# A depthwise convolution in a Trainium2 feed-forward block: three scaled copies out of PSUM by ScalarE, summed by VectorE over pairs of chunks

## The chip, the cores and the metric

The kernel runs on the 8 NeuronCores of one Trainium2 chip, one batch element per core, with no exchange between cores. Five engines per core have queues of their own and meet only through semaphores: PE (TensorE, matmuls), ACT (ScalarE), DVE (VectorE), POOL (GpSimd) and SP (which only issues DMAs). The metric is the device time of the slowest core in microseconds (us).

## The reference

Each core gets x of 4096 tokens x 1024 features. A gated linear recurrence with layer norms before and behind it gives a new x. The feed-forward block behind it is what this case is about:

```
xq  = round(layernorm(x) * 127 / max|.|) ...          # per token, 8 bit
h   = xq @ w1q.T                                        # 1024 -> 4096 hidden channels, ternary weights
h   = conv1d(h over time, conv_w (4096,1,3)) + conv_b   # depthwise, 3 taps per channel, zero padding
h   = silu(h)
out = x + layernorm(quant8(h) @ w2q.T)                  # 4096 -> 1024, per-token scale of h
```

With hidden channels on the partitions, the convolution of one channel is a sum of three time-shifted copies of its row, each times a number of that channel, plus a bias.

## The kernel before

The program has two parts. The first runs the recurrence and the first half of the weight preparation. The second (the loop `for n in range(NW + 32 + LAG + 8)`, lines 913 to 998) is the feed-forward block. It works on 8 frames of 512 tokens. A frame has 32 chunks of 128 hidden channels, so there are NW = 256 chunks n, each 128 x 512. One pass of the loop is one step n:

- `w1_mm(n)`: 8 matmuls into one of the two PSUM banks `bankW1[n % 2]`. It waits for `a_ev[n - 2]`, the instruction that last reads that bank.
- `w2_mm(m)` with m = n - 38: 8 matmuls of the second product, on a frame that is complete. They begin at n = 38, so in steps 0 to 37 PE has the first product alone. They read `h4`, a ring of NH4 chunks.
- `evac(n)` on ACT (line 678) copies the bank to `hp`, a ring of 8 chunks with two extra columns in front. `tap1(n - 1)` on ACT (695) makes the middle tap from `hp`. On DVE `conv0` (702) writes the first tap with the bias to `h4`, `conv2` (709) adds the third, `conv1` (714) adds the middle one. `silu` (721) runs on ACT over a pair of chunks, in odd steps.
- `restore` and `save` on POOL (684, 690) carry the last two columns of every chunk from one frame to the next, for four chunks at a time. Their product is read by `conv0` and `tap1`.
- `minmax` (729), `absmax_comb` (738, 740), `absmax_T`, `scales`, `bcast` find the scale per token once a frame is complete; `quant_mul` (782) and `quant_rnd` (788) on DVE quantize what `w2_mm` of the next step reads.

Every eight steps the queues also hold the input quantization of later tokens (ACT 413, 433, 450; DVE 408, 438) and the end of one group of 128 tokens: DVE `fin_stats` (829 to 832), six small POOL instructions `fin_chain` (846 to 852), ACT `fin_apply` (858) and a POOL addition (862). In steps 0 to 30 the rest of the weight preparation runs beside the first frame: POOL rounds a block of w2 (line 503), ACT takes its sign (508) in the next step.

Each engine works through its queue strictly in the order in which this loop emits instructions. The places touched by the change are `evac`, `tap1`, `conv0`, `conv2`, `conv1`, `restore`, `save`, `last_hidden` and the size of the ring.

Of the kernel before, what the change touches and what calls it, by code (L numbers as in the profile page):

```python
# [8 lines left out]
BF16 = mybir.dt.bfloat16  # L9
# [13 lines left out]
NF = 8  # L23
NXS = 11
NH4 = 72
# [52 lines left out]
def build_program():  # L78
# [79 lines left out]
    hp = sb("hp", 8 * 514, BF16)  # L158
    hs = sb("hs", 2 * 32 * 2, BF16)
    bt = [sb("bt%d" % k, 512, BF16) for k in range(3)]  # L160
# [17 lines left out]
    with st_:  # L178
# [7 lines left out]
        hp3 = hp.ap().rearrange("p (b t) -> p b t", b=8)  # L186
        hs4 = hs.ap().rearrange("p (f c t) -> p f c t", f=2, c=32)
# [461 lines left out]
        g_re, g_sv = Z(NW // 4), Z(NW // 4)  # L649
# [7 lines left out]
        g_z = G(lambda e: e.memset(hs4[:, 1, :, :], 0.0))  # L657
# [19 lines left out]
        def evac(n):  # L677
            a_ev[n] = A(lambda e: e.activation(hp3[:, n % 8, 2:514], bankW1[n % 2], AF.Identity),  # L678
                        *((v_stt[n - 8], a_bt[n - 8], g_sv[n // 4 - 2]) if n >= 8 else ()), p_w1[n])

        def restore(s):

            f, c, b = s // 8, 4 * (s % 8), 4 * (s % 2)
            g_re[s] = G(lambda e: e.tensor_copy(hp3[:, b:b + 4, 0:2], hs4[:, (f + 1) % 2, c:c + 4, :]),
                        *((v_stt[4 * s - 5], a_bt[4 * s - 5]) if s >= 2 else ()),
                        g_sv[s - 8] if f else g_z)

        def save(s):
# [184 lines left out]
        def last_hidden():  # L873
            cw3 = cwt.ap().rearrange("p (c j) -> p c j", j=3)
            h0, h1 = hs4[:, (NF - 1) % 2, :, 0], hs4[:, (NF - 1) % 2, :, 1]
            X0, X1 = hx[:, 0:32], hx[:, 32:64]
            t0 = V(lambda e: e.tensor_tensor(X0, h0, cw3[:, :, 0], OP.mult), g_sv[NW // 4 - 1])
# [35 lines left out]
        for n in range(NW + 32 + LAG + 8):  # L913
            m = n - 32 - LAG
            f1, s1 = n // 32, n % 32
            if n < NW and n % 4 == 0:
                restore(n // 4)
# [12 lines left out]
            if 0 <= n - 1 < NW:  # L930
                tap1(n - 1)
# [29 lines left out]
            if cv is not None:  # L961
                conv0(cv)
# [113 lines left out]
```

How the kernel before makes its waits and increments, by code:

```python
    def wait(self, en, *toks):  # L46
        for s, v in self.fresh(en, toks):
            self.q[en].append(lambda e, S, s=s, v=v: e.wait_ge(S[s], v))
# [1 line left out]
    def op(self, en, f, *toks, inc=True, attach=True):  # L50
        need = self.fresh(en, toks)
        on = need.pop() if need and attach and en != "t" else None
        for s, v in need:
            self.q[en].append(lambda e, S, s=s, v=v: e.wait_ge(S[s], v))
        sem = self.OWN[en] if inc else None
        if inc:
            self.cnt[sem] = self.cnt.get(sem, 0) + 1
        def emit(e, S):
            i = f(e)
            if on:
                i = i.wait_op(S[on[0]], on[1], "sem-ge")
            if sem:
                i.then_inc(S[sem], 1)
        self.q[en].append(emit)
        return (sem, self.cnt[sem]) if inc else None
# [1 line left out]
    def dma(self, en, out, in_, sem, *toks):  # L68
        self.wait(en, *toks, (sem, self.cnt.get(sem, 0)))
        self.cnt[sem] = self.cnt.get(sem, 0) + 16
        self.q[en].append(lambda e, S: e.dma_start(out=out, in_=in_).then_inc(S[sem], 16))
        return (sem, self.cnt[sem])
```

## Time and profile before

| | |
|---|---|
| median of 3 runs | 1407.6 us (1367.35 to 1545.26) |
| profiled execution | 1376.43 us; slowest core's span 1374.9 us, the other cores 1363.6 to 1373.4 us |
| busy, share of the span | PE 87%, DVE 81%, ACT 59%, POOL 35% |
| first frame alone, steps 0 to 37 | 381 to 498 us |
| both products together | 498 to 1275 us |
| second product alone and the end | 1275 to 1375 us |

A share of busy time is a mean over stages that have different limits, so it is read here by stage: which engine is full in a stretch, and what the others wait for. The granted TensorE clock is shown by the profile as a fraction of full speed. An instruction's duration reaches from its start to its end; on ACT and DVE the next one can start a little before the end of the one in front.

### The profile page before, as it was taken

The page shows a single profiled execution, that of the slowest core. Times are in us where ns is not written, and L with a number is a line of the kernel's source. Part 1 is how long each engine was busy: PE and PEld are TensorE (multiplying, and loading weights), DVE is VectorE, ACT ScalarE, POOL GpSimd, SP SyncE. Part 2 cuts the span into 40 slices and gives each one's busy share as a digit, 9 for nine tenths or more (in the row PEclk, how much of TensorE's full clock was granted, in tenths as well). Part 3 has the DMA queues.
Part 4 walks back from the last instruction along what each step waited for, and adds up shares of the span by engine and source line. Part 5 has one row for each costly group of instructions (what it writes and reads, how often), then busy time and mean ns, then how long its engine had stood idle before and what let it go on. Part 6 is the DMA issues. An engine that isn't in the chain of part 4 may idle for free.

```text
span 1374.9 us, 18804 instructions; the slowest of 8 cores (1363.6 to 1374.9 us)
## 1 busy us (share of the span) xinstructions
PE 1197.2 (87%) x6188; PEld 613.1 (45%) x6188; DVE 1119.1 (81%) x2303; ACT 812.5 (59%) x1093; POOL 477.0 (35%) x696
## 2 busy tenths in 40 slices
PE   0565778887477799999999999999999999999897
PEld 0454556665222234444444444444444444444342
DVE  1277788887679987899999999999999999988741
ACT  1785566565289955656666666665666666555101
POOL 2134465654257512223322233222332223221333
PEclk9988887777678778999999999999999999999999
DMA  9997688876265400211121111211111100100020
GB/s 191 335 322 258 204 260 262 256 245 211 82 210 161 167 25 18 79 59 47 47 77 58 50 47 47 77 62 46 46 60 65 62 31 31 58 35 31 31 92 32
DMA packets 42116, 153.86 MB, mean 112 GB/s; under 512 B 5028, under 2 KB 5028, under 8 KB 41764
## 3 DMA queue, kind: packets, MB, share of 16 engines
q1 hardware_dynamic: 41588, 150.03, 33.4%
q0 software_dynamic: 432, 2.62, 1.2%
q8 instruction: 51, 0.84, 0.3%
q14 instruction: 45, 0.37, 0.1%
HBM read 121.70 MB, written 33.55 MB: 113 GB/s over the span
## 4 chain that ended last, share of the span: by engine, by line
PE 69%; DVE 14%; ACT 7%; DMA 5%; issue 2%; POOL 1%; SPq 0%; POOLq 0%; ACTq 0%; DVEq 0%
PE pF L799 32%; PE pO L672 28%; PE pF L329 4%; DMA stg<-w1T 4%; PE pO L375 2%; DVE hsc L359 2%; DVE xs L396 2%; ACT w2q L508 2%; ACT bt L695 1%; DVE ch L362 1%; DVE ysb L364 1%; ACT hp L678 1%; DMA xs<-x 1%; PE pF L904 1%; DVE sm L383 1%
## 5 line engine op out<-in xcount | busy, mean ns | idle before, releaser
L672 PE MATMUL pO<-xqT,w1q 128*128 128x512 bf16 x2048 | 503.5, 391 | 29.3 <-ACT hp L678 20.3
L799 PE MATMUL pF<-w2q,h 128*128 128x512 fp8e4 x2048 | 484.5, 383 | 1.3 <-DVE h L788 1.3
L672 PEld LDWEIGHTS pO<-xqT,w1q 128*128 128x128 fp8e4 x2048 | 201.6, 100 | 286.1 <-issue 94.9
L678 ACT ACTIVATE hp<-pO 128x512 bf16<-128x512 f32 x256 | 152.6, 596 | 272.0 <-PE pO L672 271.7
L799 PEld LDWEIGHTS pF<-w2q,h 128*128 128x128 bf16 x2048 | 201.5, 99 | 244.4 <-issue 18.6
L709 DVE SCALAR_TENSOR_TENSOR h<-hp,cwt,h 128x512 bf16<-128x512 bf16 x256 | 234.9, 917 | 0.7
L695 ACT ACTIVATE bt<-hp,cwt 128x512 bf16<-128x512 bf16 x256 | 184.6, 721 | 6.2 <-ACT hp L678 0.4
L721 ACT ACTIVATE h<-h 128x1024 bf16<-128x1024 bf16 x128 | 135.0, 1055 | 47.3 <-DVE h L714 45.3
L846 POOL TENSOR_SCALAR sm<-sm 128x1 f32<-128x1 f32 (+1 forms) x33 | 16.9, 513 | 371.1 <-DVE sm L832 371.1
L714 DVE TENSOR_TENSOR h<-h,bt 128x512 bf16<-128x512 bf16 x256 | 119.1, 465 | 16.2 <-ACT bt L695 3.5
L702 DVE TENSOR_SCALAR h<-hp,cwt,cbt 128x512 bf16<-128x512 bf16 x256 | 108.7, 425 | 21.0 <-ACT hp L678 20.9
L782 DVE TENSOR_TENSOR h<-h,bc 128x512 bf16<-128x512 bf16 x256 | 116.1, 453 | 0.0
L862 POOL TENSOR_TENSOR yev<-yev,x2r 128x1024 f32<-128x1024 f32 (+1 forms) x33 | 79.2, 2400 | 67.6 <-ACT yev L858 67.6
L375 PE MATMUL pO<-woutT_b,ysb 128*128 128x512 bf16 x128 | 45.2, 490 | 62.5 <-DVE xs L396 60.0
L858 ACT ACTIVATE yev<-pF,sm 128x1024 f32<-128x1024 f32 (+1 forms) x33 | 39.7, 1203 | 78.6 <-POOL sm L852 78.6
L729 DVE TENSOR_TENSOR accN<-accN,h 128x1024 bf16<-128x1024 bf16 x120 | 83.8, 698 | 0.0
L329 PE MATMUL pF<-selh,wsoT_b 128*128 128x256 bf16 x512 | 80.8, 334 | 2.6 <-ACT selh L322 2.5
L729 DVE TENSOR_TENSOR accP<-accP,h 128x1024 bf16<-128x1024 bf16 x120 | 82.2, 685 | 0.0
L517 ACT ACTIVATE junk<-stg 128x1024 bf16<-128x1024 f32 x64 | 67.1, 1049 | 16.0 <-DMA stg<-w1T 14.3
L788 DVE TENSOR_SCALAR h<-h 128x512 bf16<-128x512 bf16 x256 | 73.9, 289 | 1.2
L690 POOL COPY hs<-hp 128x8 bf16<-128x8 bf16 x64 | 17.7, 276 | 161.2 <-ACT hp L678 161.2
L329 PEld LDWEIGHTS pF<-selh,wsoT_b 128*128 128x128 bf16 x512 | 61.2, 121 | 19.6 <-issue 3.3
(139 smaller groups left out, 1442.3 us busy)
## 6 DMA issues: line engine op xcount, KB each, us to landing
stg<-w1T SPq DMA_DIRECT2D x64, 512.0 KB, 13.0
xs<-x SPq DMA_DIRECT2D x32, 512.0 KB, 10.1
stg<-w2T SPq DMA_DIRECT2D x32, 512.0 KB, 8.6
x2c<-xs SPq DMA_DIRECT2D x32, 512.0 KB, 8.5
stgC<-w2T SPq DMA_DIRECT2D x32, 512.0 KB, 6.2
x2r<-x2c SPq DMA_DIRECT2D x31, 512.0 KB, 4.0
out<-yev SPq DMA_DIRECT2D x31, 512.0 KB, 2.9
x2q<-x2c SPq DMA_DIRECT2D x28, 512.0 KB, 3.3
```

The costliest lines, as they stand in the source:

```text
L329: t = P(lambda e, gi_=gi_, m=m, k=k: e.matmul(pF[:, at + 256 * gi_:at + 256 * (gi_ + 1)], wsoT[:, 1024 * k + 128 * m:1024 * k + 128 * (m + ...
L672: p_w1[n] = P(lambda e, k=k: e.matmul(bankW1[n % 2], w1q[:, HD * k + 128 * c:HD * k + 128 * (c + 1)], xT[:, :, k, :], start=(k == 0), stop ...
L678: a_ev[n] = A(lambda e: e.activation(hp3[:, n % 8, 2:514], bankW1[n % 2], AF.Identity), *((v_stt[n - 8], a_bt[n - 8], g_sv[n // 4 - 2]) if ...
L695: a_bt[n] = A(lambda e: e.activation(bt[n % 3][:, :], hp3[:, n % 8, 1:513], AF.Identity, scale=cwt[:, 3 * c + 1:3 * c + 2]), v_cv[n - 3] i ...
L702: v_ts[n] = V(lambda e: e.tensor_scalar(H_, hp3[:, n % 8, 0:512], cwt[:, 3 * c:3 * c + 1], cbt[:, c:c + 1], OP.mult, OP.add), p_w2[32 * (o ...
L709: v_stt[n] = V(lambda e: e.scalar_tensor_tensor(H_, hp3[:, n % 8, 2:514], cwt[:, 3 * c + 2:3 * c + 3], H_, OP.mult, OP.add), v_ts[n])
L714: v_cv[n] = V(lambda e: e.tensor_tensor(H_, H_, bt[n % 3][:, :], OP.add), v_stt[n], a_bt[n])
L721: a_si[n] = a_si[n - 1] = A(lambda e: e.activation(pair(n), pair(n), AF.Silu), v_cv[n])
L729: t = V(lambda e: e.tensor_tensor(acc[:, :], acc[:, :], pair(n), o), mm_tok[which], a_si[n])
L782: q_tok[m] = V(lambda e: e.tensor_tensor(piece(m), piece(m), bc2[f % 2][:, 128 * g:128 * (g + 1)].unsqueeze(1).to_broadcast([128, 4, 128]) ...
L799: p_w2[m] = P(lambda e, c=c, jj=jj: e.matmul(pb[:, 512 * jj:512 * (jj + 1)], h43[:, ring(32 * f + c), 128 * g:128 * (g + 1)], w2q[:, D * c ...
L862: g_fo[Gx] = G(lambda e: e.tensor_tensor(Y[0:np_, :], Y[0:np_, :], X2[0:np_, 0:D], OP.add), x2_ld[Gx], a_fa[Gx])
```

## The change

Line numbers in this section are those of the changed kernel for `L681` and the like in its listings. The convolution's three multiplications all move to ACT. For each chunk ACT reads the PSUM bank three times: times tap 0 into `tp[..., 0, 2:514]` (681), times tap 1 plus bias into `tp[..., 1, 1:513]` (685), times tap 2 straight into the ring `h4` (688). The shift in time lies in the column at which a copy is written. DVE then adds over a pair of chunks, 128 x 1024: `conv_first` (706) adds the first copy, `conv_mid` (712) the middle one, and both stand in even steps only. `tp` has room for three pairs. `restore` and `save` move the already scaled columns of both copies, for two chunks at a time, so there are 128 of each and not 64, and the first copy of a pair waits for its `restore`. The bank is free after the third copy. `last_hidden` adds two saved columns and needs no multiplication. The ring `h4` shrinks from 72 to 68 chunks.

```diff
         def evac(n):
-            a_ev[n] = A(lambda e: e.activation(hp3[:, n % 8, 2:514], bankW1[n % 2], AF.Identity),
-                        *((v_stt[n - 8], a_bt[n - 8], g_sv[n // 4 - 2]) if n >= 8 else ()), p_w1[n])
+            c, k = n % 32, tp5[:, n // 2 % 3, n % 2, :, :]
+            H_, old = h43[:, ring(n), :], n - NH4
+            A(lambda e: e.activation(k[:, 0, 2:514], bankW1[n % 2], AF.Identity,
+                                     scale=cwt[:, 3 * c:3 * c + 1]),
+              g_re[n // 2], v_cv[n - 6] if n >= 6 else None, g_sv[n // 2 - 3] if n >= 6 else None,
+              p_w1[n])
+            a_tp[n] = A(lambda e: e.activation(k[:, 1, 1:513], bankW1[n % 2], AF.Identity,
+                                               scale=cwt[:, 3 * c + 1:3 * c + 2],
+                                               bias=cbt[:, c:c + 1]))
+            a_ev[n] = A(lambda e: e.activation(H_, bankW1[n % 2], AF.Identity,
+                                               scale=cwt[:, 3 * c + 2:3 * c + 3]),
+                        p_w2[32 * (old // 32) + 24 + (old % 32) // 4] if old >= 0 else None)
...
         def restore(s):
...
+            f, c = s // 16, 2 * (s % 16)
+            g_re[s] = G(lambda e: e.tensor_copy(tp5[:, s % 3, :, :, 0:2], hs5[:, (f + 1) % 2, c:c + 2, :, :]),
+                        v_cv[2 * s - 5] if s >= 3 else g_z2,
+                        g_sv[s - 3] if s >= 3 else None, g_sv[s - 16] if f else g_z)
...
         def save(s):
...
+            f, c = s // 16, 2 * (s % 16)
+            g_sv[s] = G(lambda e: e.tensor_copy(hs5[:, f % 2, c:c + 2, :, :], tp5[:, s % 3, :, :, 512:514]),
+                        g_re[s - 16] if f else None, a_tp[2 * s + 1])
...
-            a_bt[n] = A(lambda e: e.activation(bt[n % 3][:, :], hp3[:, n % 8, 1:513], AF.Identity,
...
-            v_ts[n] = V(lambda e: e.tensor_scalar(H_, hp3[:, n % 8, 0:512], cwt[:, 3 * c:3 * c + 1],
-                                                  cbt[:, c:c + 1], OP.mult, OP.add),
...
-            v_stt[n] = V(lambda e: e.scalar_tensor_tensor(
-                H_, hp3[:, n % 8, 2:514], cwt[:, 3 * c + 2:3 * c + 3], H_, OP.mult, OP.add), v_ts[n])
...
-            v_cv[n] = V(lambda e: e.tensor_tensor(H_, H_, bt[n % 3][:, :], OP.add),
-                        v_stt[n], a_bt[n])
+        def conv_first(n):
+            p3 = pair(n).rearrange("p (c t) -> p c t", c=2)
+            v_ad[n] = V(lambda e: e.tensor_tensor(p3, p3, tp5[:, n // 2 % 3, :, 0, 0:512], OP.add),
+                        g_re[n // 2], a_ev[n])
+        def conv_mid(n):
+            p3 = pair(n).rearrange("p (c t) -> p c t", c=2)
+            v_cv[n] = v_cv[n - 1] = V(
+                lambda e: e.tensor_tensor(p3, p3, tp5[:, n // 2 % 3, :, 1, 0:512], OP.add), v_ad[n])
```

ACT's queue in the first frame, over two steps, before (`hp` is the copy of the bank, `bt` the middle tap, `kw` a rounded block of w2):

```order
L508 ACTIVATE w2q<-kw_66,consts 128x1024 [waits gp]
L695 ACTIVATE bt_112<-hp,cwt 128x512 [waits ac]
L678 ACTIVATE hp<-pO 128x512 [waits pe]
L508 ACTIVATE w2q<-kw_67,consts 128x1024 [waits gp]
L695 ACTIVATE bt_110<-hp,cwt 128x512 [waits ac,gp]
L721 ACTIVATE h_106<-h_106 128x1024 [waits dv]
L678 ACTIVATE hp<-pO 128x512 [waits pe]
```

The same place in the changed kernel:

```order
L507 ACTIVATE w2q<-kw_66,consts 128x1024 [waits gp]
L681 ACTIVATE tp<-pO,cwt 128x512 [waits gp,pe]
L685 ACTIVATE tp<-pO,cbt,cwt 128x512
L688 ACTIVATE h_106<-pO,cwt 128x512
L507 ACTIVATE w2q<-kw_67,consts 128x1024
L718 ACTIVATE h_106<-h_106 128x1024 [waits dv]
L681 ACTIVATE tp<-pO,cwt 128x512 [waits pe]
L685 ACTIVATE tp<-pO,cbt,cwt 128x512
L688 ACTIVATE h_106<-pO,cwt 128x512
```

Between two signs there now stand three reads of the bank where one copy and one tap stood; the first copy of every even chunk waits for POOL (`gp`).

POOL's queue around `fin_chain`, in the stage with both products, before (`hs` holds the saved columns):

```order
L690 COPY hs<-hp 128x8 [waits ac]
L684 COPY hp<-hs 128x4x2 [waits dv]
L846 TENSOR_SCALAR sm<-sm 128x1 [waits dv]
L848 TENSOR_SCALAR sm<-sm 128x1 [waits gp]
L849 TENSOR_TENSOR sm<-sm,consts 128x1 [waits gp]
L850 TENSOR_SCALAR sm<-sm 128x1 [waits gp]
L851 TENSOR_SCALAR sm<-sm,meanS 128x1 [waits gp]
L852 TENSOR_SCALAR sm<-sm 128x1 [waits gp]
L690 COPY hs<-hp 128x8 [waits ac]
L684 COPY hp<-hs 128x4x2
L862 TENSOR_TENSOR yev_126<-yev_126,x2r_128 128x1024 [waits x2l1,ac]
```

And in the changed kernel:

```order
L701 COPY hs<-tp 128x8 [waits ac]
L695 COPY tp<-hs 128x4x2 [waits dv]
L701 COPY hs<-tp 128x8 [waits ac]
L695 COPY tp<-hs 128x4x2 [waits dv]
L843 TENSOR_SCALAR sm<-sm 128x1 [waits dv]
L845 TENSOR_SCALAR sm<-sm 128x1 [waits gp]
L846 TENSOR_TENSOR sm<-sm,consts 128x1 [waits gp]
L847 TENSOR_SCALAR sm<-sm 128x1 [waits gp]
L848 TENSOR_SCALAR sm<-sm,meanS 128x1 [waits gp]
L849 TENSOR_SCALAR sm<-sm 128x1 [waits gp]
L701 COPY hs<-tp 128x8 [waits ac]
L695 COPY tp<-hs 128x4x2
```

A `save` and a `restore` stand behind the six small instructions as before, but twice as many stand in the queue in all, and ACT's first copy now waits for the `restore`.

DVE's queue over the two steps in front of `fin_stats`, before:

```order
L702 TENSOR_SCALAR h_106<-hp,cwt,cbt 128x512 [waits gp,ac]
L788 TENSOR_SCALAR h_106<-h_106 128x4x128 [waits dv]
L709 SCALAR_TENSOR_TENSOR h_106<-hp,cwt,h_106 128x512 [waits dv]
L714 TENSOR_TENSOR h_106<-h_106,bt_112 128x512 [waits dv,ac]
L782 TENSOR_TENSOR h_106<-h_106,bc_0_116 128x4x128
L702 TENSOR_SCALAR h_106<-hp,cwt,cbt 128x512 [waits ac]
L729 TENSOR_TENSOR accP<-accP,h_106 128x1024
L788 TENSOR_SCALAR h_106<-h_106 128x4x128 [waits dv]
L709 SCALAR_TENSOR_TENSOR h_106<-hp,cwt,h_106 128x512 [waits dv]
L729 TENSOR_TENSOR accN<-accN,h_106 128x1024
L714 TENSOR_TENSOR h_106<-h_106,bt_110 128x512 [waits dv,ac]
L829 BN_STATS sm<-pF 128x6 [waits pe]
```

And in the changed kernel:

```order
L785 TENSOR_SCALAR h_106<-h_106 128x4x128 [waits dv]
L779 TENSOR_TENSOR h_106<-h_106,bc_0_113 128x4x128
L706 TENSOR_TENSOR h_106<-h_106,tp 128x1024 [waits gp,ac]
L726 TENSOR_TENSOR accP<-accP,h_106 128x1024
L785 TENSOR_SCALAR h_106<-h_106 128x4x128 [waits dv]
L712 TENSOR_TENSOR h_106<-h_106,tp 128x1024 [waits dv]
L726 TENSOR_TENSOR accN<-accN,h_106 128x1024
L826 BN_STATS sm<-pF 128x6 [waits pe]
```

Six instructions per pair have become two, and all that is left of the convolution on DVE has two tensors as inputs.

## Rows read from the trace of the kernel before

**Rows 1.** Busy time by stretch, core 5: engines in us, then granted clock, DMA share, GB/s.
```profile
460.00:480.00 20.00, 15.23 (x61) 5.74 (x61) 18.40 (x34) 19.97 (x28) 9.89 (x10) 0.81 0.31 97
500.00:520.00 20.00, 20.00 (x78) 8.27 (x76) 16.09 (x39) 11.01 (x16) 2.85 (x4) 0.81 0.00 0
540.00:560.00 20.00, 20.00 (x86) 8.72 (x85) 16.09 (x35) 12.66 (x18) 4.74 (x5) 0.91 0.22 67
600.00:700.00 100.00, 100.00 (x489) 46.63 (x488) 93.43 (x208) 65.03 (x90) 28.43 (x44) 1.00 0.19 64
```

**Rows 2.** The same view, core 0, in the stretch after the first frame.
```profile
500.00:520.00 20.00, 20.00 (x95) 9.01 (x94) 18.53 (x46) 14.00 (x21) 1.91 (x6) 1.00 0.04 8
```

**Rows 3.** Chain of waits, 370 to 520 us: start, length, what.
```profile
462.20 0.61 ACT bt L695
462.81 0.48 ACT hp L678
463.30 1.04 ACT w2q L508
...
464.95 0.95 ACT h L721
...
478.37 0.49 ACT hp L678
...
498.48 2.10 PE pF L799 x8
```

**Rows 4.** ACT by line and shape, 384 to 479 us: busy, mean ns, idle before.
```profile
L508 ACT ACTIVATE w2q<-kw,consts 128x1024 fp8e4<-128x1024 f32 x31 | 35.6, 1150 | 0.0
L695 ACT ACTIVATE bt<-hp,cwt 128x512 bf16<-128x512 bf16 x32 | 23.1, 721 | 0.0
L678 ACT ACTIVATE hp<-pO 128x512 bf16<-128x512 f32 x32 | 18.9, 590 | 25.9 <-PE pO L672 25.9
L721 ACT ACTIVATE h<-h 128x1024 bf16<-128x1024 bf16 x15 | 15.8, 1054 | 1.0 <-DVE h L714 1.0
```

**Rows 5.** All engines by line and shape, 600 to 1300 us, same columns.
```profile
L672 PE MATMUL pO<-xqT,w1q 128*128 128x512 bf16 x1528 | 361.0, 379 | 0.0
L709 DVE SCALAR_TENSOR_TENSOR h<-hp,cwt,h 128x512 bf16<-128x512 bf16 x192 | 176.6, 920 | 0.0
L678 ACT ACTIVATE hp<-pO 128x512 bf16<-128x512 f32 x191 | 114.1, 597 | 207.0 <-PE pO L672 206.6
L729 DVE TENSOR_TENSOR accP<-accP,h 128x1024 bf16<-128x1024 bf16 x91 | 62.3, 685 | 0.0
L858 ACT ACTIVATE yev<-pF,sm 128x1024 f32<-128x1024 f32 x25 | 30.1, 1203 | 0.4 <-POOL sm L852 0.4
L450 ACT ACTIVATE xqT<-pT 128x1024 bf16<-128x1024 bf16 x20 | 20.4, 1019 | 0.0
```

**Rows 6.** Timeline, 700 to 732 us: start, length, engine, line.
```profile
706.82 0.55 POOL L846 TENSOR_SCALAR sm<-sm 128x1 f32<-128x1 f32 x1 [11.27 <-DVE sm L832]
710.35 1.89 PE L672 MATMUL pO<-xqT,w1q 128*128 128x512 bf16 x8
710.49 0.24 POOL L690 COPY hs<-hp 128x8 bf16<-128x8 bf16 x1
713.80 1.89 PE L672 MATMUL pO<-xqT,w1q 128*128 128x512 bf16 x8
714.06 2.42 POOL L862 TENSOR_TENSOR yev<-yev,x2r 128x1024 f32<-128x1024 f32 x1 [2.67 <-ACT yev L858]
714.19 2.84 DVE L709 SCALAR_TENSOR_TENSOR h<-hp,cwt,h 128x512 bf16<-128x512 bf16 x1
```

**Rows 7.** Timeline, 400 to 425 us, two roundings by POOL.
```profile
402.31 3.52 POOL L503 TENSOR_SCALAR kw<-stgC,wcons,consts 128x1024 f32<-128x1024 f32 x2 [2.90 <-DMA stgC<-w2T]
```

**Rows 8.** Chain of waits at the end, 1230 to 1375 us.
```profile
1274.71 0.61 ACT hp L678
1287.77 0.54 PE pT L746 x4
```

More of the change, by code:

```diff
@@ L24 @@
 NXS = 11
-NH4 = 72
+NH4 = 68
 LAG = 6
@@ L157, in build_program @@
     xqT = [xqT0, sb("xqT1", 4096, BF16)]
-    hp = sb("hp", 8 * 514, BF16)
-    hs = sb("hs", 2 * 32 * 2, BF16)
-    bt = [sb("bt%d" % k, 512, BF16) for k in range(3)]
+    tp = sb("tp", 3 * 2 * 2 * 514, BF16)
+    hs = sb("hs", 2 * 32 * 2 * 2, BF16)
     accP = sb("accP", 1024, BF16)
@@ L648, in build_program @@
                                                          Z(NW), Z(NW), Z(NW))
-        g_re, g_sv = Z(NW // 4), Z(NW // 4)
+        g_re, g_sv = Z(NW // 2), Z(NW // 2)
+        a_tp, v_ad = Z(NW), Z(NW)
         v_q, p_w2 = Z(NW), Z(NW)
@@ L655, in build_program @@
         pairW2 = [pF[:, 0:1024], pF[:, 1024:2048]]
-        g_z = G(lambda e: e.memset(hs4[:, 1, :, :], 0.0))
+        g_z = G(lambda e: e.memset(hs5[:, 1, :, :, :], 0.0))
+        g_z2 = G(lambda e: e.memset(tp5[:, :, :, 1, 513:514], 0.0))
         def ring(n):
@@ L873, in last_hidden @@
         def last_hidden():
[L874 to L877, printed above, removed]
-            t1 = V(lambda e: e.tensor_tensor(X1, h1, cw3[:, :, 1], OP.mult))
-            t0 = V(lambda e: e.tensor_tensor(X0, X0, cbt[:, :], OP.add), t0)
-            t0 = V(lambda e: e.tensor_tensor(X0, X0, X1, OP.add), t0, t1)
+            h0, h1 = [hs5[:, (NF - 1) % 2, :, k, 0] for k in range(2)]
+            X0 = hx[:, 0:32]
+            t0 = V(lambda e: e.tensor_tensor(X0, h0, h1, OP.add), g_sv[NW // 2 - 1])
             t0 = A(lambda e: e.activation(X0, X0, AF.Silu), t0)
@@ L915, in build_program @@
             f1, s1 = n // 32, n % 32
-            if n < NW and n % 4 == 0:
-                restore(n // 4)
+            if n < NW and n % 2 == 0:
+                restore(n // 2)
             if n < NW:
@@ L954, in build_program @@
                               p_w1[32 * (gq // 4 - 2) + 31] if gq >= 8 else None)
-            cv = n - 1 if 0 <= n - 1 < NW else None
+            cv = n - 1 if n % 2 == 0 and 0 <= n - 1 < NW else None
             mq = m + 1 if 0 <= m + 1 < NW else None
@@ L961, in build_program @@
             if cv is not None:
-                conv0(cv)
+                conv_first(cv)
             if mx is not None:
@@ L967, in build_program @@
             if cv is not None:
-                conv2(cv)
+                conv_mid(cv)
             if mx is not None:
                 minmax(mx, 1)
-            if cv is not None:
-                conv1(cv)
             if s1 == 2 and 1 <= f1 <= NF:
@@ L984, in build_program @@
                     load_x2(Gx)
-            if n < NW and n % 4 == 3:
-                save(n // 4)
+            if n < NW and n % 2 == 1:
+                save(n // 2)
             if m >= 8 and m % 8 == 0 and m // 8 - 1 < NG:
```

26 lines of the change are left out of this document (2 added, 24 removed).

## The prediction, made before the changed kernel had run

> **What bounds the kernel now.** I read the busy time by stretch first, then the chain of waits in the stretch that PE does not fill, then the instruction groups for prices, then the timeline for the order inside eight steps.
>
> The busy times divide the feed-forward block in two. In the first frame ACT is full (19.97 of 20 us) while PE works 15.2; from 500 us on PE is full in every stretch shown, and ACT has 65.0 of 100 us and DVE 93.4 [rows 1]. The chain of waits says the same of the first frame: it runs along ACT, sign, tap, silu, copy, with no step of another engine between them [rows 3]. From 384 to 479 us ACT runs 32 copies, 32 taps, 31 signs and 15 silus, and waited 1.0 us in all, for DVE [rows 4]. So **ACT sets the pace of the first 32 chunks, and PE that of everything behind them**: with both products a chunk takes 13.80 - 10.35 = 3.45 us [rows 6], or 3.53 with all that comes between (1528 matmuls are 191 chunks, from 600 to 1274.7 us) [rows 5, 8]. In the 674.7 us PE's matmuls of the first product waited 0.0 [rows 5].
>
> Durations must not be added up on ACT. In the chain, a copy takes 0.48 us and a tap 0.61 until the next one starts, although they last 0.59 and 0.72 [rows 3, 4]; sign and silu take 1.04 and 0.95 against 1.15 and 1.05. The next instruction starts about 0.11 before the end of the one in front, whatever the operation.
>
> **The change, part by part.**
>
> *ACT, price of a copy.* The trace has no copy out of PSUM with a scale from memory at this size. What a scale or bias operand costs is seen at 1024 columns: out of PSUM, 1019 ns without one and 1203 with two (though one writes bf16 and the other f32), 92 each [rows 5]; from SBUF, silu without one 1054, sign with one 1150, 96 [rows 4]. So I take 597 + 92 = 689 ns for the copies with a scale and 781 for the one with scale and bias. Less 0.11 each, the three hold ACT for 0.58 + 0.67 + 0.58 = 1.83 us, where copy and tap held it for 0.48 + 0.61 = 1.09: **0.74 us more per chunk**. The lower bound is that these operands cost nothing out of PSUM: 3 x 0.48 - 1.09 = 0.35. The upper bound is that nothing overlaps any more: 2 x 689 + 781 - 597 - 721 = 841 ns.
>
> *First frame.* Chunks 0 to 30 lie whole on the full engine: 31 x 0.74 = 22.9 us. The 1.0 us of waits for DVE goes, since what DVE does per pair gets shorter: 21.9 us. Behind the copy of chunk 31, which starts at 478.4, the old path is 20.1 us until the second product starts at 498.5 [rows 3]. I walked the new order with the same prices: three copies 1.9; then copies of 32, silu of 30 and 31, copies of 33 (1.83 + 0.95 + 1.83); then on DVE the adds and the minimum and maximum of that pair and the combination, some 4 us; then transposes, scales, the broadcast behind chunk 36, two more first products. It comes out at 20 us as well, because ACT got slower by about as much as DVE got faster. I take 0, give or take 2. **Sum for this stage: +22 us.** The lower price gives 31 x 0.35 = 11, the upper 31 x 0.84 + 2 = 28.
>
> *Both products.* PE is full, so ACT's new work costs nothing as long as a bank is released in time. The first product of chunk n + 2 starts 5.2 us after that of n has ended (two chunks of 3.45 less its own 1.73); three copies take 1.9, so ACT may run 3.3 us late. On average it keeps up: 28.3 chunks in 100 us, at 0.74 each on top of the 65.0, make 86 of 100, and 89 at the upper price. If that cover goes, each us that ACT is late beyond it is a us of PE.
>
> *POOL.* The 64 more saves and 64 more restores (0.24 us for a save [rows 6]) are hidden by POOL's low load, 28 of 100 us [rows 1]. But the copy of every even chunk now waits for one. Once in eight steps the six small instructions stand in front: 706.82 to 710.49, 3.7 us [rows 6], and then a save and a restore, 0.7 together. They begin when DVE has finished its statistics. By the new order that is about 6.1 us after the first product of the chunk with remainder 5 has ended, which puts the restore at 10.6 us, and the chunk that needs it has its product ready at 10.8. Even 3 us later would be inside the 3.3.
>
> *DVE.* For each pair six instructions of 512 columns go, the two dearest at 920 ns each, and two additions of 128 x 1024 come, nearest row 685 ns [rows 5]. Nothing is gained where PE is full. If the gap between their rows of 512 columns made them twice as slow, DVE would still be under its old load.
>
> *Contention.* One row speaks against additions with two tensors: beside POOL's addition of 2.42 us, which had begun 0.13 us before, a DVE instruction lasted 2.84 us where 0.92 is the mean [rows 5, 6]. In the first frame POOL's roundings of 1.76 us (3.52 for two) [rows 7] come once a step. Between the last copy of a pair and its silu ACT has a sign, three copies and a sign, 1.04 + 1.83 + 1.04 = 3.9 us, and DVE needs about 2.0 of that for add, maximum, add. One hold of 1.8 fits in, so I cost this at nothing. The Trainium skill, "SBUF — State Buffer", section "Who interferes with whom", says that a DVE instruction with two SBUF inputs contends with a GpSimd instruction that reads SBUF, and that the holder keeps the port for its whole instruction; the stretched row agrees. By that rule both remaining additions of each pair can be held, and the sum would be that of the third rival below.
>
> *The rest.* The first part of the program is untouched. SP's queue is the same. The ring of 68 chunks reuses a chunk only after second products that PE, in its own order, has already run, so it adds no wait. At the end, from the last copy at 1274.7 to the transposes at 1287.8 [rows 8], ACT needs 1.2 us more for three copies in place of one (1.83 against 0.61), and DVE saves a multiplication of 920 ns [rows 5] and three tiny instructions: 0, give or take 2.
>
> **Sum:** the profiled execution took 1376.4 us; with 21.9 for the first frame and 0 for both other stages that is **1398 us**, 1.6% more. The median of the runs shown, 1407.6, stands 31 above that execution, and the fastest 9 below.
>
> **The rivals.**
>
> *A. The forecast:* only the first frame and the end get longer, 1398 (1390 to 1406). For it: ACT is full there, and PE waits for nothing elsewhere. Chance 0.50.
>
> *B. ACT becomes the bound with both products: slower.* The place is ACT's first copy of an even chunk behind POOL's `fin_chain`. At the upper price ACT works 89 of 100 us, 25.1 of the 28.2 us of eight chunks. If the 3.7 + 0.7 us on POOL are then waited out in full, that is 29.5. The excess of 1.3 us comes 218 / 8 = 27 times, 35 us: 1433. It decides from the point where ACT's waits in eight chunks pass 28.2 less its work, 3.1 us. For it: one queue now holds copies, silus, quantization and the group's end, and POOL between two of its instructions. Against it: at my price 3.9 us are free, and the POOL instructions lie mostly beside ACT's copies. Half of that excess gives 1415. Chance 0.22.
>
> *C. The first frame grows by less: not slower.* Operands are free out of PSUM: +11, 1387. Or the clock gives some back: core 5 ran the stretch behind the first frame at a granted clock of 0.81, up to about 550 us (0.91 from 540 to 560), and core 0 at 1.00 in the same stretch with the same work [rows 1, 2]. PE worked 15.2 of 20 us in the frame before it on core 5 [rows 1], and a longer frame makes it less dense. At full clock 8 matmuls take 1.73 (half of 3.45) where the chain shows 2.10 [rows 3, 6], so the 50 us of that stretch would lose 8 or 9: 1390. Both together are 1379. Chance 0.17.
>
> *D. DVE's additions are held by POOL in the first frame: slower.* Two holds in one pair make DVE's path 2.0 + 3.5 = 5.5 us against ACT's 3.9, so 1.6 us for each of 15 pairs, 24 us on top: 1422. It decides from two holds per pair on. Against it: such waits were 1.0 us in all before [rows 4], when DVE ran six instructions per pair with two or one tensor inputs. Chance 0.08.
>
> *E. Something that no row here shows,* such as additions without the speed of the 685 ns row and slow enough to be the bound: 0.03.
>
> **How the numbers follow.** The time is A's, 1398. The range reaches from C with both gains, 1379, to B's full excess, 1433. Two per cent, about what a measurement of this kernel can tell from no change, is 27.5 us, so the line lies at 1404. A lies across it: 0.38 within, 0.12 above. C is within. B and D are above but for 0.03. Faster by 2% would need time from a stretch that PE fills: 0.03. So same is about 0.56, slower 0.41.
>
> **What would show it.** In the changed profile: three rows of about 690, 780 and 690 ns on the bank; ACT full until about 500 us; the second product starting near 520 instead of 498; 3.45 us per chunk from there; PE without a wait for the third copy. B would show as PE idle behind ACT after 540 us, with ACT waiting for POOL's restore. D would show as silu waiting for DVE in the first frame. C would show as copies near 600 ns. If the second product starts before 505, my price of the first frame is wrong.

## The result and the profile after

The changed kernel takes **1389.8 us** at the median of nine runs, and the kernel before, on the same chip, 1370.1 at the median of ten. Five of these nineteen runs lie far above the others of their kernel (1407.6 to 1545.3 us), and the ratio leaves them out. It is **1.016, with a 95% interval of 1.0147 to 1.0174**, from means of 1390.0 and 1368.1 us: 21.9 us, or 1.6%, slower.

To see where the time went I took four moments of each core from the traces: the first copy out of a bank, the first copy of chunk 31, the first matmul of the second product, and the last matmul of the first product (the start of each). Medians over the eight cores, in us:

| stretch | before | after | difference | predicted |
|---|---|---|---|---|
| first frame: first copy of chunk 0 to that of chunk 31 | 93.9 | 114.65 | +20.75 | +21.9 |
| from there to the second product | 19.6 | 18.85 | -0.75 | 0 |
| both products | 766.9 (cores 4 and 5: 776) | 767.7 | +0.8 | 0 |
| last matmul of the first product to the end | 100.65 | 101.65 | +1.0 | 0 |

So the loss is in the stage, and nearly of the size, that the sum gave. The four differences add up to 21.8 us. The same stretches as in [rows 1, 2], core 0 after (busy time of PE, PE's weight loads, DVE, ACT and POOL in us, then granted clock, DMA share, GB/s; line numbers here and below are those of the kernel that ran):

```profile
460.00:480.00 20.00, 11.81 (x44) 4.27 (x45) 9.20 (x14) 20.00 (x29) 10.29 (x12) 0.91 0.71 215
500.00:520.00 20.00, 14.42 (x78) 6.64 (x76) 13.73 (x29) 18.09 (x28) 2.36 (x10) 1.00 0.16 62
600.00:700.00 100.00, 99.92 (x495) 46.84 (x493) 73.08 (x152) 81.00 (x117) 27.04 (x62) 1.00 0.14 48
```

ACT, the fourth engine number, is full in the first frame as before, while DVE's share there is now 9.2 of 20, where it was 18.4 [rows 1]. With both products DVE has 73 of 100 instead of 93, ACT 81 instead of 65, and PE is as full as it was. The chain of waits at the end of the first frame (start, length, what) answers to [rows 3]:

```profile
490.77 1.03 ACT w2q L507
491.80 0.95 ACT h L718
493.32 0.67 ACT tp L685
...
518.47 1.89 PE pF L796 x8
```

It is still ACT, ACT, ACT, with the copy that carries a bias at 0.67 us, and the second product starts at 518.5 where it started at 498.5. From 384 to 499 us ACT's rows show no idle time at all behind its first copy, so neither PE nor POOL nor a bank kept it waiting there. The prices, by line and shape from 600 to 1300 us (busy, mean ns, idle before), beside [rows 5]:

```profile
L796 PE MATMUL pF<-w2q,h 128*128 128x512 fp8e4 x1581 | 373.4, 379 | 2.3 <-DVE h L785 2.3
L673 PE MATMUL pO<-xqT,w1q 128*128 128x512 bf16 x1552 | 366.6, 379 | 0.0
L685 ACT ACTIVATE tp<-pO,cbt,cwt 128x512 bf16<-128x512 f32 x195 | 152.5, 782 | 0.0
L688 ACT ACTIVATE h<-pO,cwt 128x512 bf16<-128x512 f32 x195 | 135.6, 695 | 0.0
L681 ACT ACTIVATE tp<-pO,cwt 128x512 bf16<-128x512 f32 x195 | 134.6, 690 | 110.4 <-PE pO L673 99.3 <-POOL tp L695 10.0
L706 DVE TENSOR_TENSOR h<-h,tp 128x1024 bf16<-128x1024 bf16 x98 | 67.7, 690 | 127.8 <-ACT h L688 126.5
```

Three copies of 690, 782 and 695 ns, where 689, 781 and 689 were forecast; additions at 690, where 685 was. PE's first product waits 0.0 there, and ACT waits for PE far more than for POOL's restore.

### The profile page after: what moved, and what is told of

It reads as the page before. It is cut to its first block, busy times and chain, and to the rows that moved or that the text cites. A ratio compares the mean times of both kernels' runs of the same rounds, so it can differ in the third digit from the quotient of the medians.

```text
span 1388.2 us, 18540 instructions; the slowest of 8 cores (1385.8 to 1388.2 us)
## 1 busy us (share of the span) xinstructions
PE 1181.0 (85%) x6188; PEld 608.3 (44%) x6188; DVE 908.3 (65%) x1788; ACT 973.0 (70%) x1349; POOL 453.7 (33%) x825
## 4 chain that ended last, share of the span: by engine, by line
PE 65%; DVE 15%; ACT 11%; DMA 5%; issue 2%; POOL 1%; SPq 0%; POOLq 0%; ACTq 0%; DVEq 0%
PE pF L796 30%; PE pO L673 26%; PE pF L328 4%; DMA stg<-w1T 3%; PE pO L374 2%; ACT tp L681 2%; ACT tp L685 2%; DVE hsc L358 2%; ACT w2q L507 2%; DVE xs L395 2%; ACT h L688 2%; DVE ch L361 1%; DVE ysb L363 1%; ACT h L718 1%; DMA xs<-x 1%
## 5 line engine op out<-in xcount | busy, mean ns | idle before, releaser
L673 PE MATMUL pO<-xqT,w1q 128*128 128x512 bf16 x2048 | 491.6, 384 | 57.1 <-ACT h L688 47.1
L681 ACT ACTIVATE tp<-pO,cwt 128x512 bf16<-128x512 f32 x256 | 185.7, 725 | 146.1 <-PE pO L673 134.9
L685 ACT ACTIVATE tp<-pO,cbt,cwt 128x512 bf16<-128x512 f32 x256 | 209.5, 818 | 0.0
L706 DVE TENSOR_TENSOR h<-h,tp 128x1024 bf16<-128x1024 bf16 x128 | 88.3, 690 | 183.4 <-ACT h L688 181.9
L688 ACT ACTIVATE h<-pO,cwt 128x512 bf16<-128x512 f32 x256 | 187.3, 731 | 0.0
L718 ACT ACTIVATE h<-h 128x1024 bf16<-128x1024 bf16 x128 | 141.0, 1102 | 31.7 <-DVE h L712 31.6
L701 POOL COPY hs<-tp 128x8 bf16<-128x8 bf16 x128 | 32.0, 250 | 341.4 <-ACT tp L685 330.3
L779 DVE TENSOR_TENSOR h<-h,bc 128x512 bf16<-128x512 bf16 x256 | 141.9, 554 | 0.0
L712 DVE TENSOR_TENSOR h<-h,tp 128x1024 bf16<-128x1024 bf16 x128 | 87.5, 683 | 0.0
L437 DVE TENSOR_SCALAR xqmB<-kqB,sm 128x1024 bf16<-128x1024 f32 x28 | 21.0, 751 | 88.2 <-ACT kqB L432 88.2
L287 PE MATMUL pT<-identb,xn 128*128 128x128 bf16 x256 | 27.3, 271 | 49.9 <-ACT xn L280 49.9
```

What stands on the lines that cost most here:

```text
L673: p_w1[n] = P(lambda e, k=k: e.matmul(bankW1[n % 2], w1q[:, HD * k + 128 * c:HD * k + 128 * (c + 1)], xT[:, :, k, :], start=(k == 0), stop ...
L681: A(lambda e: e.activation(k[:, 0, 2:514], bankW1[n % 2], AF.Identity, scale=cwt[:, 3 * c:3 * c + 1]), g_re[n // 2], v_cv[n - 6] if n >= 6 ...
L685: a_tp[n] = A(lambda e: e.activation(k[:, 1, 1:513], bankW1[n % 2], AF.Identity, scale=cwt[:, 3 * c + 1:3 * c + 2], bias=cbt[:, c:c + 1]))
L688: a_ev[n] = A(lambda e: e.activation(H_, bankW1[n % 2], AF.Identity, scale=cwt[:, 3 * c + 2:3 * c + 3]), p_w2[32 * (old // 32) + 24 + (old ...
L706: v_ad[n] = V(lambda e: e.tensor_tensor(p3, p3, tp5[:, n // 2 % 3, :, 0, 0:512], OP.add), g_re[n // 2], a_ev[n])
L712: lambda e: e.tensor_tensor(p3, p3, tp5[:, n // 2 % 3, :, 1, 0:512], OP.add), v_ad[n])
```

## The experiments

**My theory:** the whole loss is ACT's three copies in the first frame, the only stage where ACT's queue sets the pace; what DVE saves is worth nothing there, and nothing where PE is full. **Rivals:** part of the loss comes from the stage with both products (ACT or POOL's restore a little late in every group of eight chunks), or from the hand-over of banks rather than from the price of a copy. Ratios below are to the kernel before, on the same chip, with 95% intervals; the first frame is measured from the first copy of chunk 0 to that of chunk 31, the stage with both products as in the table, both as medians over the cores.

### The first frame as before, all else as changed

```diff
+            if 0 <= n - 1 < 32:
+                tap1(n - 1)
...
-            if n < NW:
+            if n < 32:
+                evac_f0(n)
+            elif n < NW:
                 evac(n)
```

`evac_f0`, `tap1`, `conv0`, `conv2` and `conv1` are the old copy, tap and DVE instructions, for chunks 0 to 31 alone.

> The first frame (32 chunks) runs the convolution of the kernel before, the other seven frames that of the changed kernel. Theory 1 (the whole loss lies in the first frame, where ACT is full): about 1370, within 4 us of the kernel before; the second product starts near 499 us and not near 518. Theory 2 (part of the loss is PE waiting for ACT or POOL while both products run): it stays above the kernel before by what those frames lose, 10 us or more.

Measured: ratio 1.0014 (0.9989 to 1.004), the first frame 93.85 us, both products 767.7 except on two cores. With the old first frame the loss is gone: what the new pipeline costs in the other seven frames (the 0.8 us of the table, on the other six cores) does not show in the time. It gains nothing there either, with 20 of 100 us taken off DVE, so DVE's relief brings no time while PE is full. Whether the new order needs a part of that relief is another question, asked below.

### The copies without their operands

```diff
-            A(lambda e: e.activation(k[:, 0, 2:514], bankW1[n % 2], AF.Identity,
-                                     scale=cwt[:, 3 * c:3 * c + 1]),
+            A(lambda e: e.activation(k[:, 0, 2:514], bankW1[n % 2], AF.Identity),
```

The same for the other two copies, bias included. Taps and bias are left out of the computation; the copies' number, size and places are unchanged.

> The three copies are made without scale and bias operands (the taps and the bias are left out of the computation). Theory 1 with the price of the prediction (92 to 96 ns per operand, four operands per chunk): 0.37 us less per chunk in the first frame, 31 x 0.37 = 11.5, so about 1378, and nothing from the other frames. If operands cost nothing: 1390. If ACT also bounds the other frames: more than 20 us less.

Measured: ratio 1.0041 (1.0022 to 1.0061); the first frame 103.1 us. From 600 to 1300 us the copies have these rows:

```profile
L685 ACT ACTIVATE h<-pO 128x512 bf16<-128x512 f32 x192 | 117.1, 610 | 0.0
L681 ACT ACTIVATE tp<-pO 128x512 bf16<-128x512 f32 x192 | 115.2, 600 | 171.6 <-PE pO L673 156.0 <-POOL tp L691 15.0
L684 ACT ACTIVATE tp<-pO 128x512 bf16<-128x512 f32 x192 | 115.2, 600 | 0.0
```

600, 600 and 610 ns against 690, 782 and 695: 85 to 91 for each operand, 0.36 us per chunk, 11.1 us in 31 chunks, and 11.55 is what the first frame lost. The stage with both products lost 1.6 us too, where nothing was expected; I did not follow that up. The Trainium skill, "ScalarE: Activation LUTs", section "What ACT_TABLE_LOAD costs", gives about 93 ns for each such operand; the trace agrees. So of the 20.75 us some 11.5 are operands, and the other 9.2 are the third read: 31 x (3 x 0.49 - 1.09) is 11.8, of which 1.0 is paid by the old frame's waits for DVE [rows 4]; the rest of the gap I did not separate.

### The signs on DVE

In the first frame ACT also finishes the rounding of the second weight matrix (`sign`, about one block per chunk). Here DVE does it with two operations on 128 x 1024, a clamp and a subtraction.

```diff
+            def sign_v():
+                t1 = V(lambda e: e.tensor_scalar(kf[:, :], kf[:, :], RC + 1.0, RC - 1.0, OP.min, OP.max), t)
+                kw_free[r] = V(lambda e: e.tensor_scalar(dst, kf[:, :], -RC, None, OP.add, saturate=False), t1)
...
-            late.append(sign)
+            late.append(sign_v if k >= 99 else sign)
```

> The changed kernel, but the ternary rounding of w2 beside the first frame is finished on DVE (two instructions per block) and not on ACT. Theory 1: ACT's step in the first frame falls from 3.7 to about 2.7 us, DVE's rises from about 1.65 to 3.0, so a step takes some 3.0 and the frame 31 x 0.7 = 22 us less: about 1368. Theory 2: the first frame is not the place, the time stays within 5 us of the changed kernel's 1390. Rival inside theory 1: DVE's additional instructions meet POOL's and DVE becomes the bound at 3.3 us or more: 1378 or above.

Measured: ratio 1.0109 (1.0065 to 1.0153), the first frame 109.3 us: 5 us gained where theory 1 hoped for over 20. Stretch 440 to 460 us, columns as above:

```profile
440.00:460.00 20.00, 10.82 (x53) 4.21 (x52) 19.76 (x29) 16.52 (x24) 13.56 (x12) 0.98 0.47 135
```

DVE (third) is now the full one at 19.8, and ACT has 16.5. The timeline of that stretch (start, length, engine) shows why DVE has so little room:

```profile
439.78 2.68 POOL L502 TENSOR_SCALAR kw<-stgC,wcons,consts 128x1024 f32<-128x1024 f32 x1
...
453.78 2.59 POOL L502 TENSOR_SCALAR kw<-stgC,wcons,consts 128x1024 f32<-128x1024 f32 x1 [0.73 <-DVE w2q L508]
...
459.02 1.50 POOL L502 TENSOR_SCALAR kw<-stgC,wcons,consts 128x1024 f32<-128x1024 f32 x1 [2.65 <-DVE w2q L508]
```

```profile
441.48 1.53 DVE L507 TENSOR_SCALAR kw<-kw 128x1024 f32<-128x1024 f32 x1
...
455.39 1.52 DVE L717 TENSOR_TENSOR h<-h,tp 128x1024 bf16<-128x1024 bf16 x1
...
457.44 0.68 DVE L507 TENSOR_SCALAR kw<-kw 128x1024 f32<-128x1024 f32 x1
```

The same DVE instruction takes 1.53 us beside POOL's rounding (439.78 to 442.46) and 0.68 where POOL is idle (456.4 to 459.0); an addition is stretched to 1.52 in the same way (0.69 as a rule), and POOL's roundings are stretched too. Both long DVE instructions end 0.55 us behind POOL's, so they look held rather than slowed. From 384 to 492 us the 28 clamps last 1027 ns in the mean and the 28 subtractions 940, where either takes 690 alone: 16 us in all, about what is missing from the expected 22. That is what the prediction priced under rival D; the Trainium skill, "SBUF — State Buffer", section "Who interferes with whom", has the same, an exclusive lock on ports that both engines share; the trace agrees.

### More work on ACT with both products

One more copy of 128 x 512 on ACT, between two buffers that nothing else reads, per chunk from chunk 64 on; in a second kernel for even chunks alone.

```diff
                 evac(n)
+                if n >= 64:
+                    a_pad[0] = A(lambda e: e.activation(pad[1][:, :], pad[0][:, :], AF.Identity),
+                                 g_pad, a_pad[0])
```

> The changed kernel with one more ACT instruction per chunk from chunk 64 on (128 x 512 bf16 from SBUF, 0.63 us, about 0.52 from start to start), whose result nobody uses. ACT works 81 of 100 us there, 28.3 chunks add 15 to 17: 96 to 98. Theory 1 (ACT has room there, 19 of 100 us): within 8 us of 1390. Theory 2 (ACT's waits for POOL and DVE use up the room): PE waits, 192 chunks x 0.3 us or more, 1420 or above.

> One more ScalarE copy (128x512, between two buffers that nothing else reads) for every second chunk from chunk 64 on, 96 in all; with one for every chunk the stage with both products took 17 us more. Theory 1 (ScalarE delays TensorE by its share of busy time, and each further per cent costs in proportion): half the copies, half the loss, 8 to 9 us, the stage at 776, the time at about 1398. Theory 2 (there is a margin that is used up only late: ScalarE at 86 to 87 of 100 still lets TensorE run through): 0 to 3 us, the time at 1390 to 1393.

Measured: with one per chunk, ratio 1.0261 (1.0232 to 1.029), the stage with both products 784.85 us (+17.2); with half of them, 1.0185 (1.0164 to 1.0207) and 770.8 (+3.1). From 600 to 1100 us ACT works 92 and 87 of 100. Neither a margin that holds (I expected at most 8 for the first) nor a loss in proportion (8 to 9 for the second): 0.8 us of loss at 81 of 100, 3.9 at 87, 18 at 92. Where PE waits in the first kernel, two rows 29 us apart and the DVE instruction in front of the first (timeline):

```profile
799.90 0.75 DVE L438 TENSOR_SCALAR xqmB<-kqB,sm 128x1024 bf16<-128x1024 f32 x1 [3.85 <-ACT kqB L433]
...
802.53 1.89 PE L799 MATMUL pF<-w2q,h 128*128 128x512 fp8e4 x8 [0.80 <-DVE h L788]
...
831.57 1.89 PE L799 MATMUL pF<-w2q,h 128*128 128x512 fp8e4 x8 [0.80 <-DVE h L788]
```

PE does not wait for ACT directly: DVE stands 3.85 us in its queue for ACT's quantization of the next tokens (L433), and the rounding of the second product's operands (L788), for which PE waits, is queued behind. From 560 to 1280 us there are ten such waits of 0.8, and five of 1.3 (and one of 0.6) at the frames' ends.

### More work on DVE with both products

Three more additions of 128 x 512 per chunk from chunk 64 on; in a second kernel one.

```diff
             if mx is not None:
                 minmax(mx, 1)
+            if 64 <= n < NW:
+                for _ in range(3):
+                    v_pad[0] = V(lambda e: e.tensor_tensor(pad[2][:, :], pad[0][:, :], pad[1][:, :], OP.add),
+                                 *g_pad, v_pad[0])
```

> Three more VectorE additions of 128x512 per chunk from chunk 64 on, on buffers that nothing else reads, about 1.0 us a chunk: more than the change took from VectorE. Theory (VectorE's relief is worth nothing in the stage with both products, since TensorE is the bound and ScalarE comes next): the stage stays within 3 us of 767.7 and the time at 1390 to 1393. Rival (VectorE's slack is what lets ScalarE's silu and the rounding arrive in time, so that the change was paid back there): the stage grows by 8 us or more, the time to 1398 or above.

> One VectorE addition of 128x512 more per chunk from chunk 64 on, at the same place where three took the stage with both products to 843 to 849 us. Three cost 1.5 us a chunk, not the 1.0 that I had put down, and filled VectorE (94 of 100). One at 0.5 us makes VectorE about 87 of 100, still below the 93 of the kernel before. Theory (VectorE's relief is worth nothing where TensorE is full): the stage stays within 2 us of 767.7, the time at 1389 to 1392. Rival (in the changed order ScalarE's silu and the next bank copy hang on VectorE's additions in time, so that part of its slack is needed): the stage grows by 5 us or more, about a third of the 78 us or less.

Measured: 1.0782 (1.076 to 1.0803) with three, which fills DVE (94 of 100) and mostly tests my sizing; 1.0272 (1.0248 to 1.0295) with one, the stage 784.5 us (+16.8). The second is the telling one, and the rival was right: DVE works 75 of 100 from 600 to 1100 us, far below the 93 of before [rows 1], and the stage still takes 17 us more. So the new order does need a part of DVE's relief. Two waits in the second kernel from 600 to 1100 us (us in total, times, longest):

```profile
ACT tp L684 <- POOL tp L698: 53.2, 16, 3.6
...
PE pT L746 <- DVE sm L426: 10.0, 5, 2.4
```

The first is large, and PE never waits for ACT's release of a bank in this stage. The second, a fifth of it, is what PE loses: one wait per frame end, 0.65 us and then 2.35 each time (1.3 under ACT's padding). From 560 to 1280 us these waits are 12.6 of the 16.8 us. The chain of waits into one of them joins the two:

```profile
839.02 0.22 DVE sm L832
839.35 0.40 POOL sm L846
...
843.38 0.50 POOL sm L852
843.88 0.31 POOL hs L704
844.42 0.69 ACT tp L684
...
846.23 1.21 ACT yev L858
...
850.25 0.69 DVE h L709
...
853.28 1.15 DVE accP L738
854.45 0.42 DVE amax L740
855.02 0.38 PE pT L746 x4
```

DVE's statistics release POOL's six small instructions; behind those stand a save and the restore that ACT's first copy waits for; ACT's lateness reaches DVE's last minimum and maximum of the frame, and so the four transposes that PE has next in its queue. This is rival B's path. In the changed kernel without padding it exists and is just not late. The same place there, in its chain of waits:

```profile
845.85 1.23 DVE accP L735
847.08 0.02 issue
847.10 0.42 DVE amax L737
...
847.67 0.38 PE pT L743 x4
```

PE's group before had ended at 847.44 (start 845.71, 1.73 long), so PE stood still for 0.2 us. The stage has six frame ends of that kind, enough for the 0.8 us of the table; there is no room left in that place.

### Work taken off ACT in the first frame

First, the third copy of every chunk on DVE, which reads the bank itself (`H = bank * tap + first copy`), in all frames; then the same with every third sign on DVE too.

```diff
+            a_ev[n] = v_ad[n] = V(lambda e: e.scalar_tensor_tensor(
+                H_, bankW1[n % 2], cwt[:, 3 * c + 2:3 * c + 3], tp5[:, n // 2 % 3, n % 2, 0, 0:512],
+                OP.mult, OP.add),
...
```

> The third copy of each chunk leaves ScalarE: VectorE reads the bank itself and writes bank times the third tap plus the first copy, one chunk at a time, in place of the addition over pairs; the second addition over pairs stays. Theory (ScalarE's queue alone sets the first frame): ScalarE keeps two copies per chunk (0.58 + 0.67 us start to start), so a step of 32 chunks costs it 1.25 per chunk beside 1.83, plus silu and signs; VectorE gains about 0.96 us a chunk and loses 0.35. The first frame is expected at 97 us from the first copy to the last chunk's (114.6 in the changed kernel, 93.9 before), the both-products stage at 767.7 still, the time at about 1372. Rival (the first frame is set by the sum of three engines handing a bank to each other, so that a later release of the bank by VectorE holds TensorE and ScalarE): the first frame stays over 106 us and the time at 1382 or more. Second rival, for the stage with both products: VectorE's 0.6 us a chunk more makes the rounding of the second product's operands late, and that stage grows by over 5 us.

> As the kernel with the third copy on VectorE, and in addition the rounding of every third block of the second weight matrix is finished on VectorE (two clamping operations) instead of by ScalarE's sign. Theory (whichever of ScalarE and VectorE is fuller sets the first frame; after the third copy's move ScalarE is the fuller one): the first frame falls to about 87 us, the time to about 1362, below the kernel before by some 8 us. Rival (VectorE is held by GpSimd's rounding beside it, 1.46 us for an operation of 0.61, as in the kernel with all signs on VectorE): the first frame does not fall below that of the kernel with the third copy alone, 97 us, and the time stays at 1372 or above.

Measured: 1.0122 (1.0101 to 1.0144), first frame 100.35 us, both products 771.2; with the signs 1.013 (1.0107 to 1.0152), first frame 102.9 where 87 was expected. The first kernel gains 14 us in the first frame and gives back 3 to each of the two stages behind it. In the second, the signs that left ACT make the first frame longer, not shorter. Their stretch 440 to 460 us, the first kernel's row, then the second's:

```profile
440.00:460.00 20.00, 14.07 (x58) 5.76 (x56) 10.67 (x19) 18.88 (x24) 9.62 (x13) 0.88 0.57 175
```

```profile
440.00:460.00 20.00, 13.46 (x54) 5.33 (x53) 15.77 (x26) 15.88 (x21) 12.96 (x15) 0.83 0.58 194
```

In the second no engine is full. PE waits for DVE to release a bank (24 and 26 us from 400 to 480 us in the two kernels). I took that for a loop of hand-overs that sets the pace, for want of banks.

So three more kernels: the third copy on DVE in the first 32 chunks alone, and four banks in turn there instead of two; then every third sign on DVE in addition; and that again with two banks.

```diff
+        def bank(n):
+            return bank4[n % 4] if n < 32 else bankW1[n % 2]
...
+        def third(n):
+            v_ev[n] = V(lambda e: e.tensor_scalar(h43[:, ring(n), :], bank(n),
+                                                  cwt[:, 3 * n + 2:3 * n + 3], None, OP.mult), a_tp[n])
```

> In the first 32 chunks alone, VectorE makes the third scaled copy (bank times tap, into the ring) and both additions over pairs stay; from chunk 32 on everything is as in the changed kernel. And the first 32 chunks take turns over four banks instead of two (two of the second product's, which has not started). Sum theory (the fullest engine's own work sets the first frame): ScalarE has per chunk 1.25 us of copies, 0.47 of silu, 1.04 of signs and 0.42 of the next tokens' preparation, 3.18, so the frame takes 31 times 3.18, 98 to 99 us, and the time is about 1374. Hand-off theory (with the third copy on VectorE a bank comes free late, and two banks are too few): it was the two banks that cost, so with four the frame falls to 98 as well, while in the kernel with the third copy on VectorE in all frames it was 100 to 101; the stage with both products is back at 767.7 in either.

> As the kernel with the third copy on VectorE in the first frame and four banks, and every third block of the second weight matrix has its rounding finished by VectorE. Sum theory: ScalarE 2.83 us a chunk, the first frame 88 us, the time about 1363, some 6 us below the kernel before. Rival (VectorE's work is stretched by GpSimd's rounding beside it, and a bank waits for it): the frame stays at 98 or above, the time at 1373 or above.

> The same with two banks in the first frame instead of four. Hand-off theory (a bank that passes from TensorE over ScalarE to VectorE is held too long for two of them): the first frame stays at 98 to 103 us, as in the kernel with the third copy and a third of the signs on VectorE, 10 us or more over the kernel with four banks. Sum theory: 88 us as with four.

Measured, in that order: 1.0032 (1.0019 to 1.0045), first frame 97.1 us; 1.0109 (1.0094 to 1.0124), 103.2 us; 1.0138 (1.0121 to 1.0155), 104.8 us. The stage with both products is back at 767.7 in all three. Stretch 440 to 460 us of the first, then of the second:

```profile
440.00:460.00 20.00, 13.39 (x61) 5.86 (x58) 14.42 (x25) 20.00 (x26) 13.22 (x14) 0.91 0.60 194
```

```profile
440.00:460.00 20.00, 12.21 (x53) 5.39 (x53) 17.53 (x27) 15.94 (x21) 12.63 (x13) 0.83 0.53 179
```

In the first ACT is full again and the sum of its work (98 to 99) holds to 2 us. In the second ACT has 4 us to spare and the frame is 6 us longer. The rival's number, 98 or above, was right, but not its reason: the ten clamps and ten subtractions take 700 and 694 ns in the mean there, so POOL does not stretch them. From 390 to 490 us POOL waits 13.8 us for DVE's part of a rounding, and PE 12.6 and 4.9 us for DVE to release a bank of either pair, in spite of four banks. Four banks against two are worth 1.6 us here, not the 10 that I expected, so the banks are not the main thing once signs stand in DVE's queue. What remains, the order in DVE's queue above all, no run tests by itself.

No version beat the kernel before. Of these five, the nearest (1.0032) takes back four fifths of the loss; only the old first frame (1.0014, with 1 inside its interval) takes back all that can be measured.

## Why the prediction was right, and where it was wrong

**The step that failed** is the one that turned the sum into chances: "Two per cent, about what a measurement of this kernel can tell from no change, is 27.5 us, so the line lies at 1404. A lies across it: 0.38 within, 0.12 above." The sum stood at +21.9 us, 1.6%; the measured ratio is 1.016 with an interval of 0.14% to either side. A difference of 1.6% is ten times what these runs leave uncertain. By the prediction's own terms, A alone (0.50) is a slower kernel, not no change, and the 0.56 for "same" should have been little more than the weight of C's smallest cases. The mechanism was not at fault; the yardstick was: it came from no row and no time of this kernel, and the three times at hand, 1367 to 1545 us, gave none.

**The term that was mis-sized** is the base of the sum, and for a reason that has nothing to do with the change. The prediction added 21.9 to an execution of 1376.4 us; the kernel before takes 1368.1 in the mean of the runs behind the ratio, so 1398 is 8 us above the 1389.8 measured. In that execution cores 4 and 5 ran the stage with both products in 776 us, the others in 766.9. The prediction saw the mean granted clock of 0.81 on core 5, between its two levels (1.2 and 2.4 GHz), behind a frame in which PE worked 15.2 of 20 us [rows 1, 2], and left the 9 us in.

In the profiled execution of the changed kernel no core pays them; in that of the kernel with the old first frame two cores do (776.7 us). Of the fourteen profiled executions, the two with a first frame of 94 us pay them, on two cores each, and the twelve with a frame of 97 us or more on none. That fits rival C, in which a longer, less dense frame in front gives the clock back, but does not prove it: the other twelve cores of those two executions had a frame as short and paid nothing. C's 1390 for that half meets the measured time, yet it is no gain of the change: the 8 or 9 us that it takes off are missing from 1368.1 too.

**The difference,** 21.9 us between the means against 21.9 in the sum, is in part luck. The four stages are off by -1.15, -0.75, +0.8 and +1.0, and these cancel.

**First frame, +21.9:** measured +20.75. The prices were right to 6 ns, and the price that was the open one, the operand out of PSUM, is shown by itself in the kernel without operands. Start-to-start times of 0.58 + 0.67 + 0.58 were the right unit. Where the 1.15 us less come from I did not separate.

**Transition, 0 give or take 2:** -0.75. **Tail, 0 give or take 2:** +1.0. One hold of DVE by POOL sits there: an instruction of 0.68 takes 2.75 us in the chain after the last copy. The kernel before has such a hold too (0.41 us become 2.57 at 1278.09, core 5), so the hold does not explain the 1.0; that stays open.

```profile
1290.09 0.60 DVE h L712
1290.69 2.75 DVE accN L726
1293.44 0.35 DVE h L779
```

**Both products, 0:** +0.8. Right in result, thin in reason. The cover that I named, 3.3 us by which ACT may be late for PE's bank, is real: ACT waited 53 us for POOL in the kernel with DVE's padding, and not one of those waits stopped PE at a bank. In the changed kernel POOL's six instructions and the restore behind them are early enough (timeline; compare [rows 6]):

```profile
804.89 0.39 POOL L843 TENSOR_SCALAR sm<-sm 128x1 f32<-128x1 f32 x1 [4.49 <-DVE sm L829]
...
807.74 0.19 POOL L695 COPY tp<-hs 128x8 bf16<-128x8 bf16 x1
...
809.20 0.69 ACT L681 ACTIVATE tp<-pO,cwt 128x512 bf16<-128x512 f32 x1 [1.28 <-PE pO L673]
```

ACT's copy at 809.2 waited for PE, 1.3 us after the restore. But I looked at the wrong end of the cover. It ends not at the bank, but at the frame's end, where DVE's absolute maximum and PE's transposes follow the last pair with nothing to spare, and, when ACT is late with the tokens' quantization, at DVE's queue.

**Rivals.** A came true. B did not, but its path is there, and 0.4 us more per chunk on DVE is enough to bring out 17 us of its 35. C's free operands are refuted (90 ns each). D did not come in this kernel: in the first frame silu waited for nothing. Its mechanism is what spoiled the kernel with all signs on DVE; in the two with every third sign it is a part at most (the sign operations lost 5 us to it in the one, nothing in the other).

## What to carry to other kernels

Look for the stage in which the engine that gets the work is already full, and price the change there first, in start-to-start times: what the other engine saved brought no time here. Idle time on an engine is not room: 6 of 100 us more on ACT with 19 idle cost 3 us, and 0.4 us a chunk more on DVE with 27 idle cost 17, because the place where a queue runs dry (here the end of a frame) decides, not the mean. Build the sum on an execution in which all cores agree. And before giving chances, set the size of the sum against the spread of such executions, not against a round percentage.

## What the hardware showed unexpectedly

Where ACT has no idle time in the record, the recorded durations grow although the pace does not change. The timeline of ACT at the start and the end of the first frame:

```profile
385.02 0.69 ACT L681 ACTIVATE tp<-pO,cwt 128x512 bf16<-128x512 f32 x1 [26.00 <-PE pO L673]
385.60 0.77 ACT L685 ACTIVATE tp<-pO,cbt,cwt 128x512 bf16<-128x512 f32 x1
...
499.63 1.28 ACT L681 ACTIVATE tp<-pO,cwt 128x512 bf16<-128x512 f32 x1
500.20 1.38 ACT L685 ACTIVATE tp<-pO,cbt,cwt 128x512 bf16<-128x512 f32 x1
500.86 1.29 ACT L688 ACTIVATE h<-pO,cwt 128x512 bf16<-128x512 f32 x1
502.05 0.69 ACT L681 ACTIVATE tp<-pO,cwt 128x512 bf16<-128x512 f32 x1
```

The same copy lasts 0.69 us at first and 1.28 after 115 us without a gap, yet the next one starts 0.58 and 0.57 behind it. At 502 a copy starts 1.19 behind the one in front instead of 0.57, and is back at 0.69. The ends keep their distance even there (501.58, 502.15, 502.74), so it is the recorded start that drifts ahead, and not the work that grows. Over the 32 copies of the frame the mean of that row is 970 ns, against 690 later. Means of durations from a full queue would have priced the three copies far too high. The drift's cause isn't known from these runs.
